# Five slot tiles in place of six for the next expert's rows, in a fused attention and mixture-of-experts kernel

**Profiler page.** The page is one execution under the profiler, slowest core; times in us unless marked ns, Lnnn a source line. Parts: engine busy times, 40 slices in busy tenths (PEclk is TensorE's granted clock), DMA queues, the critical chain, the costliest instruction groups (busy, mean ns, idle before and its releaser), DMA issues.

```text
span 1202.5 us, 20184 instructions
## 1 busy us (share of the span) xinstructions
PE 1082.6 (90%) x5929; PEld 861.0 (72%) x5930; DVE 682.8 (57%) x1434; ACT 575.7 (48%) x923; POOL 108.4 (9%) x222
## 2 busy tenths in 40 slices
PE   6978898899786349999999999999999999999995
PEld 5755465466432137888889998889999999888994
DVE  6765163466164435567565445767445544576864
ACT  2227989868869424434433333443333333344541
POOL 0000001122034210001001000101000100010101
PEclk9999999999987659999999999999999999999998
DMA  9830000111013334235234223535222422253330
GB/s 306 302 139 1 0 36 1 71 71 71 0 71 136 122 105 156 74 105 174 84 105 151 70 70 101 196 114 180 70 70 70 166 70 70 92 195 119 131 123 22
DMA packets 79513, 126.51 MB, mean 105 GB/s; under 512 B 7766, under 2 KB 40662, under 8 KB 79474
## 3 DMA queue, kind: packets, MB, share of 16 engines
q1 hardware_dynamic: 68433, 99.92, 24.7%
q0 software_dynamic: 8336, 26.01, 5.9%
q10 hardware_dynamic: 2704, 0.10, 0.2%
HBM read 91.62 MB, written 37.90 MB: 108 GB/s over the span
## 4 chain that ended last, share of the span: by engine, by line
PE 56%; issue 3%; DVE 2%; DMA 2%; ACT 0%; POOL 0%; DVEq 0%; POOLq 0%; ACTq 0%; SPq 0%
PE PS L1375 29%; PE PS L1424 26%; DMA xin<-dispatched 1%; PE PS L1363 1%; DVE hh L1051 1%; DVE y_out L1094 1%; DVE xl L1071 0%; ACT relu_out L649 0%; POOL out_dram L480 0%; DVE y_out L1081 0%; DVE w2l L1042 0%; DMA dispatched<-x_all,slot_idx 0%; PE PS L1390 0%; DVE hx L1065 0%; POOL dispatched L469 0%
## 5 line engine op out<-in xcount | busy, mean ns | idle before, releaser
L649 ACT ACTIVATE relu_out<-PS,b1T 128x512 f32<-128x512 f32 (+1 forms) x256 | 137.3, 580 | 432.6 <-PE PS L1375 365.2
L563 ACT ACTIVATE h_ring<-featT,txtT 128x512 f32<-128x512 f32 x400 | 246.7, 708 | 41.8 <-PE PS L1286 30.4
L1375 PE MATMUL PS<-xh,w1h 128*128 (+2 forms) x704 | 235.0, 334 | 9.3 <-DVE xl L1071 5.3
L1375 PE MATMUL PS<-xh,w1l 128*128 (+2 forms) x704 | 234.4, 333 | 0.0
L1375 PE MATMUL PS<-xl,w1h 128*128 (+2 forms) x704 | 234.0, 332 | 0.0
L1051 DVE CAST hh<-relu_out 128x512 fp32r<-128x512 f32 x192 | 82.2, 428 | 250.8 <-ACT relu_out L649 250.8
L1424 PE MATMUL PS<-w2h,hh 128*128 128x512 f32 x506 | 203.1, 401 | 0.0
L1424 PE MATMUL PS<-w2l,hh 128*128 128x512 f32 x506 | 197.9, 391 | 0.0
L1424 PE MATMUL PS<-w2h,hl 128*128 128x512 f32 x506 | 197.6, 391 | 0.0
L1375 PEld LDWEIGHTS PS<-xh,w1h 128*128 128x128 f32 x704 | 133.6, 190 | 19.8 <-issue 12.5
L1375 PEld LDWEIGHTS PS<-xl,w1h 128*128 128x128 f32 x704 | 133.6, 190 | 6.7
(11 more groups left out here) (192 smaller groups left out, 1138.8 us busy)
## 6 DMA issues: line engine op xcount, KB each, us to landing
w1s<-in_L_ffn_w_dram SPq DMA_DIRECT2D x64, 512.0 KB, 4.3
w2s<-in_L_ffn_w_dram SPq DMA_DIRECT2D x64, 512.0 KB, 3.6
dispatched<-blank POOLq DMA_DIRECT2D x1, 10320.0 KB, 33.5
xin<-dispatched SPq DMA_DIRECT2D x7, 1290.0 KB, 7.6
x_all<-in_x_dram SPq DMA_DIRECT2D x8, 1024.0 KB, 15.8
out_dram<-x_all SPq DMA_DIRECT2D x8, 1024.0 KB, 4.8
b2wide<-in_L_ffn_b_dram SPq DMA_DIRECT2D x8, 256.0 KB, 8.0
xin<-dispatched SPq DMA_DIRECT2D x5, 258.0 KB, 3.9
```

The lines of the kernel that those rows point to most:

```text
L563: ins = act.activation(h_ring[:, t, c, :], featT[bb % 2][:, c, :], ACT.Tanh, bias=txtT[:, c, bb, col])
L649: ins = act.activation(relu_out[:, f, cols], src, ACT.Relu, bias=b1T[:, ds(j * QF + f, 1)])
L1375: ins = pe.matmul(dst, wt[k][:, c, f * P:(f + 1) * P], xt[:, ds(e % 2, 1), c, a:z].rearrange("p k n -> p (k n)"), start=(c == 0 and m == 0 ...
```

**Old kernel.**

- time, median of 3 runs: 1203.68 us (1202.88 to 1204.52)
- the profiled execution: its time, its span: 1204.33 us, 1202.5 us
- TensorE busy: 1082.6 us (90%)
- VectorE busy: 682.8 us (57%)
- ScalarE busy: 575.7 us (48%)
- `up` products (L1375), three kinds: 235.0, 234.4 and 234.0 us
- `down` products (L1424), three kinds: 203.1, 197.9 and 197.6 us
- chain that ended last: L1375, L1424, L1363: 29%, 26%, 1% of the span
- mean granted clock of TensorE: 0.962

**Task.**

```python
# x: (8, 512, 512) -> 4096 tokens of D = 512; E = 8 experts, F_FF = 2048
x = x + xattn(layernorm(x), ctx_1024, ...)
h = layernorm(x).reshape(T, Dh)
idx = argmax(softmax(h @ gate_w.T + gate_b), axis=-1)          # top 1
capacity = ceil(1.25 * (4096 / 8))                             # 640 = 5 slot tiles of 128
buf = zeros((E, capacity, Dh)).at[idx, safe_pos].add(h * keep)
hdn = relu(einsum('ecd,edf->ecf', buf, w1) + b1[:, None, :])
eout = einsum('ecf,efd->ecd', hdn, w2) + b2[:, None, :]
x = x + eout[idx, safe_pos] * (top_prob * keep)
```

**Change tried.** The list of fills per expert goes from six entries (0, 2, 1, 3, 2, 4) to five (2, 0, 3, 1, 4). The first two pairs of units still have two fills each, in the other order of slots, and the third has one, ahead of its second `down`. The copy on ScalarE and the two operations on VectorE that belong to the sixth go too. TensorE computes the number of fills that must be split before an `up` as `base + (7 * p + 2) // 4` (0, 2, 4, 5 for the four turns) in place of `base + 2 * p` (0, 2, 4, 6).

```diff
--- before.py
+++ after.py
@@ -290,8 +290,8 @@
         def hidden_col(s, tiles):
             return s * P if tiles < NS or s < TA else AW + (s - TA) * P
 
-        FILLS = [s for p in range(NU // 2 - 1) for s in (p, p + 2)]
-        assert sorted(set(FILLS)) == list(range(NS))
+        FILLS = [s for p in range(NU // 2 - 1) for s in (p + 2, p)][:NS]
+        assert sorted(FILLS) == list(range(NS)) and NS == NU // 2 + 1
         PRE_FILLS = B + 2 + 2 * DC
         RUN_STEPS = 14
 
@@ -674,23 +674,22 @@
                     w1_high(j + 1, 1, n)
                     hidden(j)
                     if not last:
-                        x_high(fill, e + 1, p, 0)
+                        x_high(fill, e + 1, p + 2, 0)
                     w2_high(j, 0, n)
                     if not last:
-                        x_high(fill + 1, e + 1, p + 2, 1)
+                        x_high(fill + 1, e + 1, p, 1)
                     w1_high(j + 2, 0, n + 1)
                     hidden(j + 1)
                     w2_high(j + 1, 1, n)
                 j = e * NU + NU - 2
                 n = (e + 1) * (NU // 2) - 1
-                fill = NS + (e + 1) * len(FILLS) - 2
+                fill = NS + (e + 1) * len(FILLS) - 1
                 w1_high(j + 1, 1, n)
                 hidden(j)
                 if not last:
-                    x_high(fill, e + 1, NU // 2 - 2, 0)
+                    x_high(fill, e + 1, NU // 2, 0)
                 w2_high(j, 0, n)
                 if not last:
-                    x_high(fill + 1, e + 1, NU // 2, 1)
                     w1_high(j + 2, 0, n + 1)
                 hidden(j + 1)
                 w2_high(j + 1, 1, n)
@@ -1103,14 +1102,15 @@
                 def pair(j, fill, p, tail):
                     w1_low(j + 1, 1)
                     if not last:
-                        x_rows(fill, e + 1, p, 0)
-                        x_rows(fill, e + 1, p + 2, 1)
+                        x_rows(fill, e + 1, p + 2, 0)
+                        if not tail:
+                            x_rows(fill, e + 1, p, 1)
                     hidden(j, 0)
                     if not last:
-                        x_low(fill, e + 1, p, 0)
+                        x_low(fill, e + 1, p + 2, 0)
                     w2_low(j, 0)
-                    if not last:
-                        x_low(fill + 1, e + 1, p + 2, 1)
+                    if not (last or tail):
+                        x_low(fill + 1, e + 1, p, 1)
                     if not (last and tail):
                         w1_low(j + 2, 0)
                     hidden(j + 1, 1)
@@ -1121,7 +1121,7 @@
                 w2_low(e * NU + 1, 1)
                 with dve.Fori(0, NU // 2 - 2) as p:
                     pair(e * NU + 2 * p + 2, NS + e * len(FILLS) + 2 * p, p, False)
-                pair(e * NU + NU - 2, NS + (e + 1) * len(FILLS) - 2, NU // 2 - 2, True)
+                pair(e * NU + NU - 2, NS + (e + 1) * len(FILLS) - 1, NU // 2 - 2, True)
                 residual(e)
                 if not last:
                     first_turn(e + 1)
@@ -1434,7 +1434,8 @@
                 with pe.Fori(0, NU // 2) as p:
                     j = e * NU + 2 * p
                     b = base + 2 * p
-                    up(e, j + 1, 1, n, b)
+                    done = base + (7 * p + 2) // 4
+                    up(e, j + 1, 1, n, done)
                     with pe.If(p < 1):
                         pe.wait_ge(s_yr, e * NS + 1)
                         down(j, 0, n, first=True)
@@ -1442,10 +1443,10 @@
                         down(j, 0, n)
                     e_up = e + (p + 1) // (NU // 2)
                     n_up = pe.value_load(tiles_ctl[0:1, ds(e_up, 1)], min_val=1, max_val=NS)
-                    up(e_up, j + 2, 0, n_up, b)
+                    up(e_up, j + 2, 0, n_up, done)
 
                     def next_rows(m):
-                        with pe.If(p < NU // 2 - 1):
+                        with pe.If(p < NU // 2 - 1 - m):
                             fill(b + m, m, j + 2)
 
                     next_rows(0)
```

**Outcome.** Run time stayed within half a per cent, down by 0.38%.

With five fills the kernel took 1199.52 us (median, 1197.11 to 1200.42) against 1204.21 us before in the same comparison: a ratio of 0.9962, 95% interval 0.995 to 0.9973, 4.7 us less. The forecast was 1198.8 us, in a range from 1196.8 to 1201.0.

What follows compares the result with a forecast made beforehand. The prediction took TensorE to set the pace in the expert stage; 3.1 us of fills plus 1.8 us of waits made 4.9 us, so 1203.7 - 4.9 = 1198.8 us, range 1196.8 to 1201.0.

Steps and rivals of the forecast that it cites:

- A fill costs 0.44 us on TensorE: Expert stage, TensorE: four transposes of one slot tile take 0.44 us; one fill fewer in seven experts gives 3.1 us.
- It costs that wherever it stands: Expert stage: nothing else runs on TensorE during a fill, so each costs its full 0.44 us at any place.
- The wait goes, about 0.9 us twice: Third pair of both three-tile experts that fetch rows: TensorE's wait for xl goes, 1.8 us in all.
- Half a unit of down products is too short behind the second fill: Three-tile experts: ScalarE and VectorE can't split the tile in time, so TensorE waits for xl six times, 5.3 us.
- The other four waits stay, the order of slots changes nothing: Three-tile experts: pairs one and two keep both fills and their xl waits; one transfer brings all five slots.
- the rival by which TensorE's register arithmetic would show: Head of TensorE's loop: fill-count arithmetic costs 0.2 us 28 times, 5.6 us, time about 1204.5; no separate chance given.
- The sum, 3.1 + 1.8 = 4.9 us: Whole kernel: 3.1 us from seven dropped fills plus 1.8 us from two vanished xl waits, giving 1198.8 us.
- The waits didn't move to another split: Case for three-tile experts: waits only move to another split, 3.1 us remain, time 1200.6 us; no separate chance given.

**Why the prediction was right in its sum, and where a step of it was wrong.**

The main cause of the 4.7 us: the sixth fill (four transposes of one slot tile on TensorE, then a copy on ScalarE and a split into a low part, xl, on VectorE) stood in the third pair of units of each of seven experts. "Third pair" is here the stretch that holds the fills, from one `up` over the `down` to the end of the next `up`. In the five experts with four or five slot tiles the fill was paid in TensorE's time, 0.53 us (17.45 to 16.92 us for the third pair) and 0.47 us (21.85 to 21.38). In the two with three tiles it was paid through VectorE, whose second xl ended after TensorE was ready for the next `up`; there the third pair went from 14.60 to 13.05 us, 1.55 us each. So 2 x 0.53 + 3 x 0.47 = 2.5 us from five experts, and 3.1 us from two.

- **A fill costs 0.44 us on TensorE: right.** With only the four transposes put back into the changed kernel, the third pair grew by 0.44 us with three tiles (13.05 to 13.49), 0.48 with five and 0.47 with four. The forecast counted 0.44 where 0.47 to 0.53 came back; the rest is the `down` that the fill no longer cuts in two, 5.49 us in one piece against 2 x 2.77 us, and small changes of the `up` around it.
- **It costs that wherever it stands: wrong for three tiles.** With three of the second fill's four transposes taken out but its normalising, copy and split kept, a three-tile expert's third pair still lasted 14.59 us, as before (14.60). Its end was set by VectorE, and TensorE's 0.33 us only turned into a longer wait (six waits of 6.0 us in all, before 5.3). Taking the splits away is what freed the time; after that the fill's 0.44 us counts in full. The forecast added the two prices, 0.44 for the fill and 0.88 for the wait, and the sum came out because both halves of the fill left together. Without the other half, TensorE's part (three quarters of it) was worth 0.01 us, and the rest 1.11 us (14.60 to 13.49). With five tiles the same cut of the transposes gave its full 0.33 us, but with four only 0.07 us: the step was wrong there too in part.
- **The wait goes, about 0.9 us twice: right in kind, too small.** It was 14.60 - 13.49 = 1.11 us twice. The 0.2 us left out are in the `up` behind the wait: an `up` that starts off a wait takes 4.43 us, one with its inputs long there 4.18 us. The list of waits, from which the 0.9 us came, doesn't hold that part.
- **Half a unit of down products is too short behind the second fill: right only for that order of work.** VectorE ran the split of w2, 1.22 us, between the two low parts. With the two statements swapped in the kernel of six fills, all six waits of TensorE for xl went and the kernel took 1199.43 us, ratio 0.9957 (0.9941 to 0.9972), as much as the change itself gave. The Trainium skill, "TensorE: Matmul & The Clock Gate", section "Architectural detail: the array is 16× 32×32, not 1× 128×128", says that the queues of ScalarE and VectorE are strictly first in, first out. The trace agrees: the second low part started at 805.36 us, as the split of w2 begun at 804.23 us drew to its end, and started ahead of it once its statement stood ahead.
- **The other four waits stay, the order of slots changes nothing: right.** After has four waits, 3.7 us. With six fills in the new order, and the count of fills worked out in the new form, the kernel took 1204.3 us, ratio 0.9992 (0.9976 to 1.0009), and its third pairs agree with those of before to 0.03 us. That also settles the rival by which TensorE's register arithmetic would show, 0.2 us in each of 28 turns: there is no such time in the rows.

The sum, 3.1 + 1.8 = 4.9 us, so held by terms that were each a little too small (5.6 us from the third pairs, 5.2 us in the whole expert stage of the two profiled executions), against 4.7 us in the medians. The 95% interval of the change, 3.3 to 6.0 us, holds all of these, so that 4.9 came within 0.2 us of 4.7 is in part luck and no proof of the single terms. The attention stage, which no kernel here changes, ended 0.8 us later in the profiled execution of after (first `up` of the experts at 444.55 us, before 443.76); over the profiled executions of all six kernels that start lay between 443.13 and 447.50 us, so the 0.8 us are no larger than what differs from execution to execution. The waits didn't move to another split: after, no `up` waits in the third pairs.

**What to carry to other kernels.**

Price a piece of work that is dropped by stage and by case (here by the number of tiles): it is worth the time on the engine that sets the pace there, and an engine with 57% busy can set it for a few us. When a small tile is prepared in the shadow of a longer one, look at what stands ahead of its last operation on the in-order engine; moving one 1.22 us operation behind it was worth as much here as leaving out a whole tile per expert (1199.43 us with the swap and six fills, 1199.52 us with five fills). Whether the swap and the five fills add up wasn't tried.

**What the runs showed of the hardware.**

- A transpose's record lasts 272 ns in the median (270 to 326) between 520 and 1170 us of the kernel before, at a granted clock of 1.00, but four follow each other in 0.44 us, 0.11 us each: the cost is read from the chain, not from the mean of the row. The Trainium skill, "TensorE: Matmul & The Clock Gate", section "PE-mode transpose", has about 275 ns for a 128x128 transpose of 16-bit data within a kernel; the records here are like it, for 32-bit data, and the step from one to the next is less than half of it.
- An `up` whose last input comes only just in time is slower without a wait in the list. With six fills and xl moved ahead of the split of w2, xl was complete at 803.49 us (802.80 + 0.69); the `up` started at 803.99 us and took 4.39 us, against 4.18 us in the changed kernel, where xl had been there for 0.88 us. With four tiles and the second fill cut to one transpose it took 5.71 us against 5.44. The trace shows the time at the head of the `up`: in the slow three-tile one the weight load of its first product started at 803.94 us, with the product itself (803.95); in the changed kernel it started at 804.31, 0.22 us ahead of the product (804.53) and under the `down`. From the last product of the `down` to the second of the `up` that made 0.63 us against 0.40; behind it the products follow each other at about 0.17 us in both. Why the load didn't start sooner, no run shows.
